# Attention heads in 32-partition strips, and another filling of the opening, in a four-layer kernel on eight cores

**Trace summary.** The page is one execution under the profiler, slowest core; times in us unless marked ns, Lnnn a source line. Parts: engine busy times, 40 slices in busy tenths (PEclk is TensorE's granted clock), DMA queues, the critical chain, the costliest instruction groups (busy, mean ns, idle before and its releaser), DMA issues.

```text
span 350.5 us, 7334 instructions; the slowest of 8 cores (346.2 to 350.5 us)
## 1 busy us (share of the span) xinstructions
PE 325.2 (93%) x2848; PEld 196.2 (56%) x2848; DVE 264.7 (76%) x440; ACT 216.5 (62%) x458; POOL 108.5 (31%) x164
## 2 busy tenths in 40 slices
PE   8988999999999999999999997798789999999891
PEld 6465333333333333333334455587669989999690
DVE  0865799999999999999995026768658788777755
ACT  2756688888888888888888842212542535444331
POOL 1704004443334440000000015420021598667013
PEclk9989899999999999999999999899999999999986
DMA  6790000000000000000000060483000000000000
GB/s 179 202 288 29 0 4 1 3 4 2 2 3 3 1 3 1 3 3 1 3 3 1 3 118 4 122 180 65 6 2 3 0 2 0 3 2 2 0 0 15
DMA packets 7864, 11.08 MB, mean 32 GB/s; under 512 B 1555, under 2 KB 6675, under 8 KB 7318
## 3 DMA queue, kind: packets, MB, share of 16 engines
q1 hardware_dynamic: 7296, 9.20, 10.6%
q0 software_dynamic: 384, 1.05, 1.2%
q10 hardware_dynamic: 150, 0.36, 0.4%
HBM read 7.14 MB, written 0.13 MB: 21 GB/s over the span
## 4 chain that ended last, share of the span: by engine, by line
PE 77%; DVE 12%; ACT 3%; issue 3%; POOL 2%; DMA 1%; SPq 1%; POOLq 0%; DVEq 0%; ACTq 0%
PE ps_lo L675 21%; PE ps_lo L663 17%; PE ps_hi L641 8%; PE ps_hi L971 3%; PE ps_hi L972 3%; PE ps_hi L973 3%; PE ps_lo L742 2%; PE ps_lo L971 2%; PE ps_lo L973 2%; PE ps_lo L972 2%; PE ps_hi L1064 1%; DMA k_rep<-qk_p 1%; DVE tok L1567 1%; DVE xa L1388 1%; PE ps_lo L649 1%
## 5 line engine op out<-in xcount | busy, mean ns | idle before, releaser
L1336 DVE TENSOR_REDUCE mx<-ps_hi 128x2 f32<-128x1024 f32 x128 | 155.0, 1224 | 17.4 <-PE ps_hi L641 15.7
L1174 ACT ACTIVATE probs<-ps_lo 128x512 f32<-128x512 f32 x256 | 138.5, 598 | 26.3 <-PE ps_lo L663 21.3
L675 PE MATMUL ps_lo<-probs,v_all 128*32 128x256 f32 x1024 | 82.4, 394 | 1.8
L663 PE MATMUL ps_lo<-q,k 64*128 64x512 f32 x256 | 67.4, 497 | 1.3 <-ACT q L1113 1.0
L663 PEld LDWEIGHTS ps_lo<-q,k 64*128 64x128 f32 x256 | 26.1, 184 | 53.2 <-ACT probs L1174 41.1
L641 PE MATMUL ps_hi<-k,q 64*128 64x512 f32 x256 | 53.4, 407 | 0.2 <-DVE mx L1336 0.2
L675 PEld LDWEIGHTS ps_lo<-probs,v_all 128*32 128x32 f32 x1024 | 20.8, 108 | 48.0 <-ACT probs L1174 44.5
L456 POOL TENSOR_SCALAR mx_parts<-mx_whole 128x8 fp32r<-128x8 f32 x16 | 3.7, 233 | 118.3 <-issue 59.9
L526 POOL TENSOR_TENSOR tok_side<-tok_side,y_scaled 128x256 f32<-128x256 f32 (+1 forms) x36 | 28.3, 813 | 8.6 <-ACT y_scaled L1265 8.6
L1567 DVE SCALAR_TENSOR_TENSOR tok<-ps_hi,w_rt,tok 128x256 f32<-128x256 f32 (+1 forms) x52 | 23.9, 509 | 7.0 <-PE ps_hi L973 6.7
L641 PEld LDWEIGHTS ps_hi<-k,q 64*128 64x128 f32 x256 | 25.2, 189 | 3.2 <-ACT q L1113 1.1
(11 more groups left out here) (311 smaller groups left out, 475.6 us busy)
## 6 DMA issues: line engine op xcount, KB each, us to landing
w_raw<-w_exp SPq DMA_DIRECT2D x4, 1024.0 KB, 10.0
q_rep<-qk_p SPq DMA_DIRECT2D x12, 128.0 KB, 3.7
k_rep<-qk_p POOLq DMA_DIRECT2D x8, 128.0 KB, 3.6
x0T<-x_t SPq DMA_DIRECT2D x2, 256.0 KB, 4.3
q<-mrow SPq DMA_DIRECT2D x32, 4.0 KB
q_rep<-seg_rows SPq DMA_DIRECT2D x2, 256.0 KB, 4.4
k_rep<-seg_rows SPq DMA_DIRECT2D x2, 256.0 KB, 4.9
k_rep<-qk_p SPq DMA_DIRECT2D x4, 128.0 KB, 3.9
```

What stands on the lines that cost most here:

```text
L663: pe.matmul(score0_bank(n, s), k0[rows, k_at:k_at + P], q0[rows, q_at:q_at + QN], start=True, stop=True, tile_position=(s * BAND, 0)).then ...
L675: mm = pe.matmul(o_bank()[32 * r:32 * r + 32, 0:OW], v_all[:, at:at + 32], probs[:, n % P_RING, r * OW:(r + 1) * OW], start=(kb == 0), sto ...
L1174: act.activation(probs[:, n % P_RING, a * QN:(a + 1) * QN], score0_bank(n, a), ACT.Exp).then_inc(s0_free, 1)
L1336: dve.reduce_max(mx0[:, j % 2, c, :, i], max0_banks(m).rearrange("p (h n) -> p h n", h=2), AX_X).then_inc(max0_done, 1)
```

**Starting point.**

| what | value |
|---|---|
| median of 3 runs | 352.79 us (352.09 to 353.5) |
| profiled execution, its own time | 352.62 us |
| its span on the slowest core | 350.5 us (cores 346.2 to 350.5) |
| PE busy | 325.2 us, 93% |
| DVE busy | 264.7 us, 76% |
| ACT busy | 216.5 us, 62% |
| POOL busy | 108.5 us, 31% |
| window 20 to 30 us | PE 9.19, DVE 5.45, ACT 4.70 busy; granted clock 0.83 |
| window 30 to 40 us | PE 8.19, DVE 5.92, ACT 7.00 busy; granted clock 0.89 |
| window 100 to 140 us | PE 39.48, DVE 37.84, ACT 34.76 busy; granted clock 1.00 |
| 128 reductions of the maxima (DVE) | 155.0 us busy, 1224 ns each |
| 256 exponentials of the scores (ACT) | 138.5 us busy, 598 ns each (neighbours overlap) |

**Task.**

```python
q = (x @ Wq).reshape(b, s, H, HD)            # H = 16, HD = 8, s = 1024
k, v = (x @ Wk).reshape(b, s, KV, HD), (x @ Wv).reshape(b, s, KV, HD)   # KV = 4
attn = einsum(q, k) * HD ** -0.5 + slopes[h] * (pos_k - pos_q)
out = einsum(softmax(attn), v) @ Wo
x = layernorm(x + out)
x = layernorm(x + real(ifft(fft(x) @ (w_re + i*w_im))) + bias)
x = layernorm(x + dilated_segment_attention(x, W_qkv, W_out))
x = layernorm(x + moe_attention(x, sim_matrix, gates, q/k/v/o_proj))    # 16 experts
```

**Change tried.** Each head now has a strip of 32 partitions, so the four heads of a key group stand in one tile, and 16 placements serve instead of 24. Heads 0 and 1 of a group use row tiles 0 and 1, heads 2 and 3 use row tiles 2 and 3. Since the maxima run 12 units ahead and a job has 8, the maxima of a unit and its scores lie in different row tiles in half of the units and in the same ones in the other half. The Fourier products leave the opening: they run in units 5, 13, 21 and 29 and the similarity lengths in unit 37, each in free columns of the outputs' bank, with their ACT copies beside them, and their buffers no longer share memory with `heads`. The values' product is cut in four pieces between maxima and at unit 0. Thirteen maxima (0 to 12) come before unit 0 instead of twelve, the transpose of the first job's maxima follows maxima 10, and dummy fp32 products of ones and x are put between the last of them.

```diff
-PLACED = 6 * G
+PLACED = 4 * G
...
             for g in range(1, G):
-                pool.tensor_scalar(place[:, g * 5 * P:(g + 1) * 5 * P], w0[:, W_PLACE:W_MORE],
+                pool.tensor_scalar(place[:, g * BLOCKS:(g + 1) * BLOCKS], w0[:, W_PLACE:W_MORE],
                                    w0[:, W_GROUP + g:W_GROUP + g + 1], None, ALU.mult).then_inc(place_rest, 1)
...
+            def sim_lengths():
+                pool.wait_ge(sim_root, 1)
...
             def place_rows(n):
-                g, b, a = placement(n)
-                dst, at, first = placed_bank(n), slice(a * QN, (a + 1) * QN), g * 5 * P
-                if b is None:
-                    mm = pe.matmul(dst, place[:, first + 4 * P:first + 5 * P], kk[:, at], start=True, stop=True)
+                g, queries, a = placement(n)
...
+                dst, at, first = placed_bank(n), slice(a * QN, (a + 1) * QN), g * BLOCKS
+                if queries:
+                    pe.matmul(dst, place[:, first:first + P], q_hi[:, at], start=True, stop=False)
+                    mm = pe.matmul(dst, place[:, first + P:first + 2 * P], q_lo[:, at], start=False, stop=True)
                 else:
...
+                    mm = pe.matmul(dst, place[:, first + 2 * P:first + 3 * P], kk[:, at], start=True, stop=True)
...
-            def values0():
-                pe.wait_ge(placed_act, placed(4 * G - 1))
-                for t in range(NT):
+            def values0(quarter):
+                if quarter == 0:
+                    pe.wait_ge(mrow0_set, 1)
+                for t in range(2 * quarter, 2 * quarter + 2):
                     mm = pe.matmul(o_bank()[:, t * 32:(t + 1) * 32], x0T[:, t * P:(t + 1) * P],
                                    w0[:, W_FIRST:W_FIRST + G * DH], start=True, stop=True)
...
-            def dft_first():
+            def dft_real():
                 pe.wait_ge(ld_dft, 7 * 16)
...
+                pe.matmul(free_columns(), wre_sb, cos_sb, start=False, stop=False, skip_group_check=True)
+                pe.matmul(free_columns(), wim_sb, sin_sb, start=False, stop=True, skip_group_check=True).then_inc(dft_a, 1)
...
                 for s in range(2):
-                    rows = slice(s * BAND, (s + 1) * BAND)
+                    first = (2 * b + s) * STRIP
+                    rows = slice(first, first + STRIP)
                     mm = pe.matmul(max0_banks(m)[:, s * QN:(s + 1) * QN], q0[rows, q_at:q_at + P],
-                                   k0[rows, k_at:k_at + QN], start=True, stop=True, tile_position=(s * BAND, 0))
+                                   k0[rows, k_at:k_at + QN], start=True, stop=True, tile_position=(first, 0))
                 mm.then_inc(max0_ps, 1)
...
-                rows = slice(s * BAND, (s + 1) * BAND)
-                q_at, k_at = (2 * g + b) * S + a * QN, g * S + kb * P
+                first = (2 * b + s) * STRIP
+                rows = slice(first, first + STRIP)
+                q_at, k_at = g * S + a * QN, g * S + kb * P
                 pe.matmul(score0_bank(n, s), k0[rows, k_at:k_at + P], q0[rows, q_at:q_at + QN], start=True, stop=True,
-                          tile_position=(s * BAND, 0)).then_inc(s0_ps, 1)
+                          tile_position=(first, 0)).then_inc(s0_ps, 1)
...
+            def keep_streaming(dst, width):
+                pe.matmul(dst[:, 0:width], ones[:], x0T[:, 0:width], start=True, stop=True)
+
...
+            for m in range(2, AHEAD + 1):
+                if m < 9:
+                    place_rows(2 * m - 1)
+                    if 2 * m < PLACED:
+                        place_rows(2 * m)
+                maxima(m)
+                if m == 9:
+                    pe.wait_ge(placed_act, placed(12))
+                elif m == 10:
+                    max_T(0)
+                elif m == 11:
+                    values0(0)
+                    values0(1)
+                elif m == 12:
+                    values0(2)
+                if m in (9, 10):
+                    keep_streaming(bank(0), QN)
+                elif m > 11:
+                    keep_streaming(bank(0), QN // 2)
+
+            for n in range(NU + 2):
+                if n < NU:
                     scores(n, 0)
                     scores(n, 1)
-                if 2 - AHEAD <= n < NU - AHEAD:
+                if 0 < n < NU - AHEAD:
                     maxima(n + AHEAD)
                 if n >= 2:
                     outputs0(n - 2)
+                elif n == 0:
+                    values0(3)
+                    keep_streaming(bank(2), QN // 2)
                 j, k = (n + 3) // KB, n - (NU - AHEAD)
-                if n % 2 and n < 6 - AHEAD:
-                    place_group((n + AHEAD) // 2 + 1)
-                if n == -5:
-                    values0()
-                    dft_first()
+                if n == 5:
+                    dft_real()
+                elif n == KB + 5:
+                    dft_imaginary()
+                elif n == 2 * KB + 5:
+                    dft_second()
+                elif n == 3 * KB + 5:
+                    dft_third()
+                elif n == 4 * KB + 5:
                     sim_norms()
-                if n == -3:
-                    pe.wait_ge(sim_root, 1)
-                    place_rows(16)
-                    dft_second()
...
@@ scalar engine
-            for n in range(2, 4 * G):
+            for n in range(2, PLACED):
                 place_act(n)
...
+                if n == 0:
+                    values_out()
+                elif n == 4:
+                    gates_exp()
+                if n % KB == 5 and n // KB < 5:
+                    dft_copies(n // KB)
```

More of the change, by code:

```diff
@@ L47 @@
 STRIP = 32
-BAND = 64
 BIAS0 = 24
 MAX0 = 26
-PAIRS = 2 * G
 W_FIRST = 2 * P
 W_PLACE = W_FIRST + G * DH
-W_MORE = W_PLACE + 5 * P
-W_GROUP = W_MORE + PAIRS + 1
+BLOCKS = 3 * P
+W_MORE = W_PLACE + BLOCKS
+W_GROUP = W_MORE + G + 1
 W_END = W_GROUP + G
-PLACED = 6 * G
+PLACED = 4 * G
 WARM = 9
@@ L162, in build @@
         att, attT_all, zT_all = sb("att", [P, S]), sb("attT", [P, S]), sb("zT", [P, S])
-        cos_sb, sin_sb, nsin_sb, wre_sb, wim_sb, a_re, a_im = (heads[:, n * P:(n + 1) * P] for n in range(7))
         v_sum = xb[:].rearrange("p (f t) d -> p f t d", f=NQ)
@@ L172, in build @@
         first = ExitStack()
-        q0 = sb("q0", [P, PAIRS * S], F32R, first)
+        q0 = sb("q0", [P, G * S], F32R, first)
         k0 = sb("k0", [P, G * S], F32R, first)
         v_all = sb("v_all", [P, G * KB * 32], F32, first)
+        dft = sb("dft", [P, 7 * P], F32, first)
+        cos_sb, sin_sb, nsin_sb, wre_sb, wim_sb, a_re, a_im = (dft[:, n * P:(n + 1) * P] for n in range(7))
         first.close()
@@ L263, in placement @@
         def placement(n):
-            if n >= 4 * G:
-                return (n - 4 * G) // 2, n % 2, 1
-            return n // 4, (0, None, None, 1)[n % 4], (0, 0, 1, 0)[n % 4]
+            if n >= 3 * G:
+                return n - 3 * G, True, 1
+            return n // 3, n % 3 == 0, n % 3 // 2
         def placed_bank(n):
-            return bank(n % 4) if n < 4 * G else bank((2, 1, 2, 1, 2, 0, 1, 2)[n - 4 * G])
+            return bank(n % 4)
         def placed(n):
@@ L360, in store_max @@
                 for part in range(2):
-                    row, at = MAX0 + part, (2 * g + b) * S + a * QN
-                    dst = q0[row:row + BAND + 1:BAND, at:at + QN].bitcast(F32)
+                    row, at = 2 * b * STRIP + MAX0 + part, g * S + a * QN
+                    dst = q0[row:row + STRIP + 1:STRIP, at:at + QN].bitcast(F32)
                     sp.dma_start(dst.rearrange("h (i n) -> h i n", n=P),
@@ L448, in parts_of @@
                                    ALU.subtract).then_inc(w_lo_set, 1)
+            def sim_lengths():
+                pool.wait_ge(sim_root, 1)
+                pool.tensor_tensor(sim_n[:], sim_n[:], half[:], ALU.pow).then_inc(sim_step, 1)
+                pool.wait_ge(sim_step, 1)
+                pool.tensor_scalar(sim_n[:], sim_n[:], 1e12, None, ALU.min).then_inc(sim_step, 1)
+                pool.wait_ge(sim_step, 2)
+                pool.tensor_tensor(sim_n[:], sim_sb[:], sim_n[:], ALU.mult).then_inc(sim_ready, 1)
             for j in range(JOBS):
@@ L463, in _ @@
                         parts_of(n)
+                if j == 10:
+                    sim_lengths()
             def value_blocks():
@@ new lines, in place_rows @@
+                if n == 5:
+                    pe.wait_ge(placed_dve, 1)
+                elif n >= 4:
+                    pe.wait_ge(placed_act, placed(n - 4))
+                if g and n < 3 * G:
+                    pe.wait_ge(place_rest, g)
+                dst, at, first = placed_bank(n), slice(a * QN, (a + 1) * QN), g * BLOCKS
+                if queries:
+                    pe.matmul(dst, place[:, first:first + P], q_hi[:, at], start=True, stop=False)
+                    mm = pe.matmul(dst, place[:, first + P:first + 2 * P], q_lo[:, at], start=False, stop=True)
+                else:
```

(134 more changed lines are left out.)

58 lines of the change are left out of this document (12 added, 46 removed).

**After the run.** Slower: a run takes 3.2% more time than it did.

| | before | after |
|---|---|---|
| median of 4 runs | 353.14 us | 365.58 us (362.0 to 367.13) |
| ratio of the undisturbed runs | 1 | 1.032 (95% interval 1.027 to 1.038) |
| profiled run, its own time | 352.62 us | 362.0 us |
| span of its slowest core | 350.5 us | 359.9 us |
| span of its fastest core | 346.2 us | 341.5 us |

The account below looks back on a forecast made before the run. The prediction took PE to limit the loop, with DVE right behind. From 352.8 us it subtracted 7 us for the opening and 3.5 us for the loop, giving 342.3 us, range 338.3 to 346.8.

Parts of the forecast that it names:

- The sum: Whole kernel: 352.8 us less 7 us for the opening and 3.5 us for the loop gives 342.3 us.
- the prediction's strongest way to the other side: Opening and loop: added PE work, slow 32-row tiles and a fallen clock; 1.37 us a unit, 355 us; slower: chance 0.03.
- Scores 7 us earlier: Opening: with only the maxima's own way left, scores start near 28 us and exponentials near 28.5, 7 us earlier.
- the maxima's DMA: Opening: the DMA between the ACT copy and the first scores, estimated at 2.2 us from the late jobs.
- 3.5 us net from the loop: Loop of 128 units: four row tiles at once shorten PE's half of the units; 3.5 us net gain after added Fourier work.
- DVE's 10 us: Loop: DVE's reductions with the small maximum take some 10.0 us a job, a floor right behind PE's 10.34 us.
- The forecast's own bound: Loop: DVE's floor allows at most 0.34 us a job, under 5 us over 14 jobs; Fourier products cost PE about 2 us.
- Nothing changes behind the loop: After the loop of 128 units: no change in time expected.

**Why the prediction was wrong, and where it was right.**

**The main cause.** The kernel was expected to be 3% faster and became 3.2% slower because on three of the eight cores TensorE's granted clock fell to 0.50 at the end of the new opening, at 29.5 to 29.9 us, and stayed there for 20, 37.5 and 48 us of the loop; the slowest core sets the time, and it took 359.9 us where a core at full clock took 341.5 us. With only the dummy products of the opening made more and wider, so that no core's clock fell, the same kernel took 346.7 us, 1.7% less than before. Two parts of the change work together. The new opening (the values' 32-column products between maxima over 32 rows) has too little filling; without any filling the clock fell on all eight cores and the time was 378.7 us. And the loop's products cover 32 rows instead of 64, and such a loop doesn't bring a fallen clock back soon. The kernel before, with nothing changed but its score and maxima products cut from 64 to 32 rows, took 458.9 us instead of 353.2: a clock that fell at or just before the loop's start stayed down for 256 to 263 us on five of eight cores and for 61, 10 and 10 us on the others, though with 64 rows it was back after 3 to 7 us. That the rows also lengthen the stay in the changed kernel is carried over from there; in it, without filling, 24 dummy products over 32 rows left a core at half clock for 78 us (median) and 24 over 128 rows for 60 us, but none at all for 42 us.

**The step that failed** is the granted clock in the loop. The sum had no term for it, and the prediction's strongest way to the other side, "the lighter opening lets the granted clock fall so that the loop begins at half speed", was priced at 355 us and counted as unlikely (slower: 0.03). It happened. The price stood for a unit of 1.37 us throughout; at half clock most units took 1.74 or 2.16 us, and the stay ran over 10, 17 and 21 units, which made the three cores 6.1, 15.0 and 18.4 us longer. The profile before showed falls on five of eight cores, which should have made it the main question. The other half of that rival did not come true: the loop in 32-row tiles is no slower at full clock, 10.20 us for a late job instead of 10.34 to 10.38.

**Scores 7 us earlier.** Predicted start of the exponentials 28.5 us; they came at 29.1 to 30.1 us on the five cores whose clock did not fall. On the two cores of the kernel before whose clock fell nowhere ahead of the loop or in it they had come at 34.6 and 35.6 us, so the shorter path gave about 5.4 us. Right in mechanism, a little too large: the maxima's DMA, estimated at 2.2 us from late jobs, let the first scores start 3.6 us behind the ACT copy.

**3.5 us net from the loop.** This term failed in size and sign. The gain of a single job is there: 10.20 us at full clock instead of 10.34 to 10.38. PE's unit with four tiles is 1.00 us instead of 1.23, but DVE, busy 88.7 of 92 us on such a core (86 to 178 us), and the wait for the maxima's DMA at each job's start hold the job near DVE's 10 us, as was predicted. Nine such jobs gained 1.7 us. But the four jobs behind the first, with most of the Fourier products, took 2.0 us more, and the stretch from the first exponentials to the first output copy 0.7 us more. From the first exponentials to the last output copy a core at full clock took 170.8 to 171.0 us, against 170.2 and 170.6 us before: the loop did not become shorter. The forecast's own bound, under 5 us over 14 jobs, less 2 us for the Fourier products, left less than 3 us in any case.

**Nothing changes behind the loop.** Right: the last output copy comes at 200.0 us instead of 204.7 (two cores at full clock), and the spans, 341.5 and 346.2 us, differ by the same 4.7 us.

**The sum.** The predicted 342.3 us lies close to the spans of the five cores whose clock did not fall, 341.5 to 342.3 us (a kernel time is about 2 us more), but that is luck. The forecast had two gains of 7 and 3.5 us; cores at full clock gained about 5 us (346.2 and 347.4 us before). The rest is that the 352.8 us it started from contain the short falls of the clock before, with a slowest core of 350.5 us, and no term of the sum spoke of them.

**What to carry to other kernels.**

Before moving work out of an opening or a gap, look at the granted clock there, on every core: where it already falls for 3 us now and then, what follows decides whether a fall costs a few us or 20. A PE that counts as busy may still lose the clock; put enough wide, full-row filling into such a stretch that no core falls, and try a little more than seems needed, as one more wide product and two of double width turned 365.6 into 346.7 us. Before cutting the rows of a loop's products, ask what happens if the loop is entered at half clock. When one core sets the time, compare the fastest cores too: they tell what a change is worth once the disturbance is gone.

**What the runs showed of the hardware.**

A PE at 100% busy can stay at half clock for over 250 us: 100.00 of 100 us busy at 0.50. The same loop at 1.00 stays there: 180 us on two cores of the same run, while five others stood at 0.50. The Trainium skill, "TensorE: Matmul & The Clock Gate", section "Part 1: The HAM clock gate (the "warmup" mystery)", says that the throttled state is the default and that activity releases the throttle, set by how busy PE has been. Its two levels agree with this trace (0.50 and 1.00, with units of 2.16 and 1.23 us); but the profile's busy time does not tell when the clock comes back: with equal busy time and equal durations, it was back at 1.00 after 3 to 7 us with 64-row products (three cores), and with 32-row products after 10, 10, 61 and, on five cores, 256 to 263 us. By busy time alone the kernel before with 32 rows would have stayed at 353 us; it took 458.9.

The same section of the Trainium skill warns that a granted clock in a trace can be unreliable. Here the durations bear it out: the same score product takes 0.50 us at 1.00 and 0.79 us at 0.50.

One product over 128 rows and 512 columns a unit didn't bring the clock back early (27 to 96 us at 0.50). What exactly is counted stays open.
